# Linear attention with a mixture of experts on one core: bank reads first in each step, key and query sums a step later, expert weights on another queue, a new order in the tail

### What does this kernel compute?

```python
def _L0_attn_ref(x, Wq, bq, Wk, bk, Wv, bv, Wo, bo):
    q = (x @ Wq.T + bq).reshape(Bx, Tx, H, D)
    k = (x @ Wk.T + bk).reshape(Bx, Tx, H, D)
    v = (x @ Wv.T + bv).reshape(Bx, Tx, H, D)
    q = jax.nn.elu(q) + 1.0
    k = jax.nn.elu(k) + 1.0
    kv = jnp.einsum('bthd,bthe->bhde', k, v)
    denom = jnp.einsum('bthd,bhd->bth', q, k.sum(axis=1))
    num = jnp.einsum('bthd,bhde->bthe', q, kv)
    out = num / jnp.clip(denom, 1e-06, None)[..., None]
    return out.reshape(Bx, Tx, Cx) @ Wo.T + bo
...
def _L0_ffn_ref(x, Wg, W1, W2):
    logits = xt @ Wg
    probs = jax.nn.softmax(logits, axis=-1)
    topw, topi = jax.lax.top_k(probs, TOP_K)
    topw = topw / jnp.sum(topw, axis=-1, keepdims=True)
    combine = jnp.sum(jax.nn.one_hot(topi, E, dtype=xt.dtype) * topw[..., None], axis=1)
    h = jax.nn.relu(jnp.einsum('nd,edf->enf', xt, W1))
    y = jnp.einsum('enf,efd->end', h, W2)
    out = jnp.einsum('ne,end->nd', combine, y)
...
x = x + _L0_attn_ref(xn, ...) + _L0_ffn_ref(xn, ...)
```

### What does the change do?

In each step of the first part, ScalarE now reads the key, logit and query banks and takes the exponential before its other work; before, the other work stood first. VectorE adds the positive part to keys and queries of a step at the head of the next step. The expert weights are loaded by the queue of SyncE, which also loads x, and no longer by ScalarE's. Means and variances come from VectorE (bn_aggr) and no longer from a chain on GpSimd, and normalizing and turning the next group stand in other steps. The high and low parts of the queries have steps of their own (LEAD, REST). In the tail VectorE scales the next group's queries ahead of an addition that waits for a projection, and the additions stand later. SyncE issues the loads of the second part's first two blocks before the last additions end.

```diff
 
-        WEIGH, SCALE, TURN, SPLIT, PROJECT, ADD = range(6)
-        STEADY = (7, 9, 11, 12, 13, 14)
-        LAST = (6, 9, 10, 11, 15, 16)
+        WEIGH, SCALE, TURN, LEAD, REST, PROJECT, ADD = range(7)
+        STEADY = (7, 8, 10, 11, 12, 13, 14)
+        LAST = (6, 9, 10, 11, 13, 15, 18)
 
...
+            def load_ffn(c):
+                wait(sp, ffn_split, c - 1)
+                e, kind = chunk(c)
+                src = w1_rows[e][:, kind:kind + 1] if kind < HALVES else w2_rows[e][:, 2 * kind - FC:2 * kind - FC + 2]
+                sp.dma_start(wraw[:, c % 2].rearrange("p (a n) -> p a n", n=src.shape[2]), src).then_inc(ffn_raw[c % 2], 16)
...
+            def step(p, ks):
+                for k in ks:
+                    b = STEP * p + k
+                    e = sp.value_load(expert_of[0:1, bass.ds(b, 1)], min_val=0, max_val=E - 1)
+                    load_w1(b, k, 0, e)
+                    load_rows(b, k)
+                    load_w1(b, k, 1, e)
+
+            LAST_LOAD = NT + TILES * (GROUPS - 1) + LAST[ADD] - 2
+
             for at in range(SLOTS):
+                if at == LAST_LOAD + 1:
+                    a_ended(sp)
+                    sp.wait_ge(table_ready, 4)
+                    step(0, range(2))
                 if at % TILES == 0 and at // TILES + 3 < GROUPS:
                     load_x(at // TILES + 3)
+                if at % 2 == 1 and at // 2 + 2 < CHUNKS:
+                    load_ffn(at // 2 + 2)
                 if at < TT and at % 4 == 2:
                     store_w1(at // 8, at % 8 // 4)
...
 
-            a_ended(sp)
-            sp.wait_ge(table_ready, 4)
-
...
-
-            blocks(sp, step)
+            step(0, range(2, STEP))
+            step(1, range(STEP))
+            with sp.Fori(2, BLOCKS // STEP) as p:
+                step(p, range(STEP))
+            step(BLOCKS // STEP, range(BLOCKS % STEP))
...
             def inverse_deviation(n):
 
                 k = n % 2
-                mean, spread = stats[:, k, :, 1::3], stats[:, k, :, 2::3]
-                pool.wait_ge(stats_ready, TILES * (n + 1))
-                pool.tensor_tensor(msum[:, :], mean[:, :, 0], mean[:, :, 1], ALU.add).then_inc(m_step, 1)
-                pool.tensor_tensor(mdiff[:, :], mean[:, :, 0], mean[:, :, 1], ALU.subtract).then_inc(m_step, 1)
-                pool.tensor_tensor(qsum[:, :], spread[:, :, 0], spread[:, :, 1], ALU.add).then_inc(m_step, 1)
-                pool.wait_ge(m_step, M_STEPS * n + 2)
-                pool.tensor_scalar(mdiff[:, :], mdiff[:, :], 0.5, None, ALU.mult).then_inc(m_step, 1)
-                pool.wait_ge(m_step, M_STEPS * n + 3)
-                pool.tensor_scalar(qsum[:, :], qsum[:, :], 1.0 / C, EPS, ALU.mult, ALU.add).then_inc(m_step, 1)
-                pool.tensor_scalar(minus_mean[:, k], msum[:, :], -0.5, None, ALU.mult).then_inc(mean_ready, 1)
-                pool.wait_ge(m_step, M_STEPS * (n + 1))
-                pool.tensor_tensor(msq[:, :], mdiff[:, :], mdiff[:, :], ALU.mult).then_inc(squared, 1)
-                pool.wait_ge(squared, n + 1)
-                pool.tensor_tensor(var_eps[:, :], msq[:, :], qsum[:, :], ALU.add).then_inc(var_ready, 1)
+                pool.wait_ge(moments_ready, TILES * (n + 1))
+                wait(pool, rstd_ready, n)
+                pool.tensor_scalar(var_eps[:, :], moments[:, k, :, 1], EPS, None, ALU.add).then_inc(var_ready, 1)
+                wait(pool, shift_ready, n)
+                pool.tensor_scalar(minus_mean[:, :], moments[:, k, :, 0], -1.0, None, ALU.mult).then_inc(mean_ready, 1)
                 pool.wait_ge(var_ready, n + 1)
                 wait(pool, xn_ready, TILES * (n - 1))
                 pool.tensor_tensor(rstd[:, k], var_eps[:, :], minus_half[:, :], ALU.pow).then_inc(rstd_ready, 1)
                 pool.wait_ge(rstd_ready, n + 1)
                 pool.wait_ge(mean_ready, n + 1)
-                pool.tensor_tensor(shift[:, k], minus_mean[:, k], rstd[:, k], ALU.mult).then_inc(shift_ready, 1)
+                pool.tensor_tensor(shift[:, k], minus_mean[:, :], rstd[:, k], ALU.mult).then_inc(shift_ready, 1)
...
-                if at % TILES == 0 and at // TILES + 2 < GROUPS:
-                    inverse_deviation(at // TILES + 2)
+                if at % TILES == 3 and at // TILES + 3 < GROUPS:
+                    inverse_deviation(at // TILES + 3)
...
             for at in range(SLOTS):
                 n, t = at // TILES, at % TILES
                 s, v = sequence_end(at)
                 w, u = unit(at)
+                if at < TT:
+                    key_parts(at)
+                    copy_logits(at)
+                    query_parts_of(at)
+                    exponential(at)
                 if s is not None and v == 2:
                     copy_sums(s)
                 if s is not None and v == 4:
                     copy_turned(s)
                 if s is not None and v == 8:
                     leading_m(s)
-                g = attention(at, SPLIT)
+                g = attention(at, LEAD)
                 if g is not None:
                     leading_q(g)
                 if w is not None and u == (1 if w < UNITS - 1 else 0):
                     gate_exp(w)
                 if at < TT:
-                    if t == 0 and n + 1 < GROUPS:
-                        normalize(n + 1, 2)
-                    if t == 2 and n + 1 < GROUPS:
+                    if t == 1 and n + 1 < GROUPS:
                         leading_xn(n + 1)
                     if at % 2 == 0:
                         leading_ffn(at // 2)
-                    key_parts(at)
-                    copy_logits(at)
-                    query_parts_of(at)
-                    exponential(at)
-                    if at % 2 == 1 and at // 2 + 2 < CHUNKS:
-                        load_ffn(at // 2 + 2)
-                    if t == 3 and n + 2 < GROUPS:
-                        normalize(n + 2, 0)
+                    if t > 0 and n + 2 < GROUPS:
+                        normalize(n + 2, ((), (0,), (1, 2), (3,))[t])
...
+            def tile_moments(n):
+
+                dve.wait_ge(stats_ready, TILES * (n + 1))
+                wait(dve, var_ready, n - 1)
+                wait(dve, mean_ready, n - 1)
+                for t in range(TILES):
+                    nc.vector.bn_aggr(out=moments[:, n % 2, t, :], in_=stats[:, n % 2, t, :]).then_inc(moments_ready, 1)
...
+                if 0 <= at - 1 < TT:
+                    key_query(at - 1)
                 if last_unit and u == 0:
                     top_values(w)
                     top_experts(w)
...
-                g = attention(at, SPLIT)
+                g = attention(at, REST)
                 if g is not None:
                     rest_of_q(g)
-                if s is not None and v == 8:
-                    rest_of_m(s)
-                for pair in range(2):
-                    g = attention(at, ADD, pair)
-                    if g is not None:
-                        add_attention(g, pair)
+                if at < TT and t == 2 and n + 1 < GROUPS:
+                    rest_of_xn(n + 1)
+                g = attention(at, ADD)
+                if g is not None:
+                    add_attention(g, 0)
+                g = attention(at, SCALE) if at >= TT else None
+                if g is not None:
+                    invert(g)
+                    scale(g)
+                g = attention(at, ADD, 1)
+                if g is not None:
+                    add_attention(g, 1)
                 if s is not None and v == 6:
                     mask_kv(s)
+                if s is not None and v == 9:
+                    rest_of_m(s)
                 if at < TT:
-                    if t == 2 and n + 1 < GROUPS:
-                        rest_of_xn(n + 1)
-                    key_query(at)
-                    if t == 0 and n + 2 < GROUPS:
-                        tile_stats(n + 2, range(TILES - 1, TILES))
-                    if t == 3 and n + 3 < GROUPS:
-                        tile_stats(n + 3, range(TILES - 1))
+                    if t == 2 and n + 3 < GROUPS:
+                        tile_stats(n + 3, range(TILES))
+                        tile_moments(n + 3)
                     if at % 2 == 1:
                         rest_of_ffn(at // 2)
                 if w is not None and not last_unit:
...
                 g = attention(at, WEIGH)
                 if g is not None:
                     weigh(g)
-                g = attention(at, SCALE)
+                g = attention(at, SCALE) if at < TT else None
...
                         pe.wait_ge(xn_split, HALVES * (n + 1))
                     keys_and_queries(at)
-                    if t == 1 and n + 1 < GROUPS:
+                    if t == 0 and n + 1 < GROUPS:
                         turn(n + 1)
                 for pair in range(2):
                     g = attention(at, PROJECT, pair)
```

(61 more changed lines are left out.)

### Where does the old version spend its time?

How to read it: one execution, slowest core, us unless ns; L and a number is a source line. 1 busy time by engine, 2 the same in 40 slices (tenths; PEclk the granted TensorE clock), 3 DMA queues, 4 the chain that set the end, 5 groups by cost and what they waited for, 6 DMA issues and landing times.

```text
span 905.0 us, 19105 instructions
## 1 busy us (share of the span) xinstructions
PE 758.5 (84%) x5548; PEld 718.8 (79%) x5549; DVE 430.7 (48%) x1081; ACT 386.7 (43%) x922; POOL 424.2 (47%) x484
## 2 busy tenths in 40 slices
PE   5676686878786887577599999999999999999992
PEld 4575576767676776456599999999999999999992
DVE  4453557666767667865133333243333334333330
ACT  5666565555554653110043433443443443443441
POOL 5227775726272636600025455454636454544644
PEclk9988889889889988785599999999999999999997
DMA  5325553635364434432579999999999999999973
GB/s 174 99 77 163 167 179 126 195 125 188 116 201 142 160 129 139 149 104 94 188 228 250 261 262 252 247 267 251 267 253 259 248 260 269 239 270 247 267 199 41
DMA packets 86722, 175.33 MB, mean 194 GB/s; under 512 B 10898, under 2 KB 42644, under 8 KB 86676
## 3 DMA queue, kind: packets, MB, share of 16 engines
q1 hardware_dynamic: 52164, 127.64, 43.6%
q0 software_dynamic: 27168, 37.70, 20.5%
q10 hardware_dynamic: 7344, 9.44, 3.8%
HBM read 120.28 MB, written 54.46 MB: 193 GB/s over the span
## 4 chain that ended last, share of the span: by engine, by line
PE 65%; ACT 10%; DVE 9%; issue 6%; DMA 4%; POOL 3%; ACTq 1%; SPq 1%; POOLq 0%; DVEq 0%
PE ps_y L1105 21%; PE ps_h L1105 21%; PE ps_kq L1105 7%; PE ps_o L1105 5%; PE ps_x L1269 4%; PE ps_g L1146 3%; DMA xg<-rows_by_expert 2%; POOL rows_by_expert L550 2%; ACT xa L617 2%; ACT kqf L649 2%; DVE stats L770 1%; PE ps_t L1194 1%; ACT kqf L630 1%; PE ps_o L1211 1%; ACT qs L678 1%
## 5 line engine op out<-in xcount | busy, mean ns | idle before, releaser
L585 POOL DMA_INDIRECT out<-ys,token_u x142 | 220.9, 1555 | 300.1 <-issue 124.0
L1105 PE MATMUL ps_y<-w2s,hts 128*128 x1704 | 220.9, 286 | 0.0
L1105 PE MATMUL ps_h<-xgs,w1b 128*128 128x256 f32 x1704 | 214.5, 282 | 3.0 <-DVE xgs L1076 3.0
L1105 PEld LDWEIGHTS ps_h<-xgs,w1b 128*128 128x128 f32 x1704 | 207.8, 190 | 3.8 <-DVE xgs L1076 3.6
L1105 PEld LDWEIGHTS ps_y<-w2s,hts 128*128 128x128 f32 x1704 | 208.3, 191 | 0.0
L1105 PE MATMUL ps_kq<-wkq,xns 128*128 128x264 f32 (+1 forms) x768 | 127.6, 322 | 69.7 <-ACT logits L644 66.8
L1105 PEld LDWEIGHTS ps_kq<-wkq,xns 128*128 128x128 f32 x768 | 114.1, 215 | 79.5 <-ACT kqf L630 73.5
L550 POOL DMA_INDIRECT rows_by_expert<-xa,slot_u x124 | 128.7, 1038 | 83.1 <-DVE slot_u L858 48.1
L1081 DVE SCALAR_TENSOR_TENSOR hts<-ps_h,hts 128x512 fp32r<-128x512 f32 x142 | 97.4, 686 | 114.3 <-ACT hts L737 114.2
L743 ACT ACTIVATE ys<-ps_y,factor 128x256 f32<-128x256 f32 x142 | 59.6, 471 | 131.6 <-PE ps_y L1105 116.6
L737 ACT ACTIVATE hts<-ps_h 128x512 fp32r<-128x512 f32 x142 | 85.4, 602 | 43.5 <-PE ps_h L1105 43.5
(11 more groups left out here) (158 smaller groups left out, 757.3 us busy)
## 6 DMA issues: line engine op xcount, KB each, us to landing
w1b<-w_split SPq DMA_DIRECT2D x142, 512.0 KB, 5.5
xg<-rows_by_expert SPq DMA_DIRECT2D x71, 266.0 KB, 4.9
wraw<-in_L_ffn_W ACTq DMA_DIRECT2D x32, 256.0 KB, 3.2
w_split<-w1p SPq DMA_DIRECT2D x32, 256.0 KB
xr<-in_L_attn_x SPq DMA_DIRECT2D x32, 256.0 KB, 3.6
out<-xr SPq DMA_DIRECT2D x32, 256.0 KB, 2.1
xt<-in_L_attn_x SPq DMA_DIRECT2D x15, 512.0 KB, 3.9
out<-ys,token_u POOLq DMA_INDIRECT x142, 6.3
```

The source lines that it names most:

```text
L585: pool.indirect_dma_start(out_tokens, bass.IndirectOffsetOnAxis(ap=token_u[:, k, s:s + 1], axis=0), ys[:, k, s], None, compute_op=ALU.add) ...
L1105: ins = nc.tensor.matmul(out, stationary(s_), moving(m_), start=first and i == 0, stop=last and i == len(PASSES) - 1)
```

### What were the times without the change?

| | |
|---|---|
| measured time, median of three | 915.7 us (913.1 to 916.77) |
| time of the profiled execution | 906.75 us |
| its span in the profile | 905.0 us, granted clock 0.914 |
| TensorE busy | 758.5 us, 84% |
| VectorE, ScalarE, GpSimd busy | 430.7, 386.7, 424.2 us |

### Did it help?

Change in run time: -8.8%.

The kernel after takes 833.77 us (median of four, 833.2 to 838.7) against 915.32 us before on the same chip: a ratio of 0.912 (95% interval 0.908 to 0.916). The profiled executions are 831.8 and 905.0 us long.

A forecast was written before the change was run, and what follows sets the result against it. TensorE does most of the work, held up mainly by waits for ScalarE's banks and, in the tail, scaled queries. Gains of 30 + 9 + 6 = 45 us from 915.7 give about 870 us, range 846 to 893 us.

The forecast's parts named there:

- The sum: Whole kernel: gains of 30 us in the steps, 9 in the tail and 6 before the second part, 45 us together.
- nearly all of the arithmetic: Whole kernel: the prediction said the transfers and nearly all of the arithmetic stay.
- Steps, forecast 30 us: First part's steps: half of TensorE's 59.0 us wait for ScalarE to empty the key and logit bank goes, 30 us.
- small new wait: Steps: turning the next group a step earlier shortens the slack behind the query splits and makes a new, smaller wait.
- three links: Steps: ScalarE's other work before the banks, its load waiting for VectorE's split, VectorE's 99.0 us wait for the exponential.
- Tail, forecast 9 us: Tail: scaling ahead of the addition removes 9 us of TensorE's 11.2 us wait in 40 for scaled queries.
- about 7: Tail: VectorE's own work of about 7 us a group sets the pace instead of 8 to 10 us.
- Between tail and second part, forecast 6 us saved: Last addition to second part's first product, 7.3 us: loads now run beneath the tail, saving 6 us.
- Second part, forecast unchanged: Second part: TensorE, busy for 432.05 of 440 us, stays as it is.
- The way to the other side: First part: 16 groups wait about 4 us each for query splits, losing about 64 us; about 935 us, slower chance 0.04.
- the ring: Steps: VectorE waits for ScalarE's exponential, ScalarE for VectorE's split, TensorE for the banks ScalarE then reads late.

### Why was the prediction wrong, step by step?

Forecast were 870 us (846 to 893); measured were 833.8 us, a ratio of 0.912 (0.908 to 0.916). The direction was right, the size was not.

**The main cause of the outcome.** Most of the gain comes from one moved line: VectorE adds the positive part to a step's keys and queries at the head of the next step. In the kernel before, with this alone the time was 858.5 us (ratio 0.941, 0.936 to 0.947), and the 64 steps took 267.6 us from 30 us on against 320.6 before and 267.9 with the whole change. Taken out of the changed kernel it cost 43.7 us (877.5 us). VectorE had stood at each step's exponential and then made its splits late; ScalarE waited for them with the key and query banks unread, and TensorE for the banks. The second cause is the order of the tail, with scaling ahead of an addition and the additions later: with the old order put back alone in the changed kernel, it cost 19.9 us (853.7 us). The statistics by bn_aggr, the moved normalizing and turning and the earlier loads of the second part were not tried one by one.

**The step that failed: TensorE's busy time was held fixed.** The sum took 45 us of idle time out of TensorE's path and left "nearly all of the arithmetic" as it was. The idle time fell by 46.0 us, 34.2 in the steps and 11.8 behind them. But TensorE's busy time fell too, by 18.5 and 9.6 us, with a granted clock of 0.92 and not 0.88 in the steps and of 0.81 and not 0.70 behind them. Those 28.1 us make the miss in the profiles, which show 73.2 us of gain. The medians show 81.5; the other 8 us lie in no profile, since the profiled execution of before was faster than its median. In the steps of before, eleven batches of twelve key and query products took 2.5 to 2.9 us and not about 1.8, each right behind a wait of 4.0 to 6.7 us for the banks; in the changed kernel there were two such batches. That idle time lowers the clock was shown by filling it in the tail: with unused products put where TensorE waits in the old tail, and nothing else changed, the kernel took 898.8 against 913.6 us before (ratio 0.986, 0.979 to 0.993), and the clock from 370 us to the end of the tail was 1.00 and not 0.68. For the steps it is read from the traces and was not tried.

The Trainium skill says in "TensorE: Matmul & The Clock Gate", section "What's actually happening", that "the default state is throttled, and activity releases the throttle". The tails agree: twelve products of a half projection take 2.86 us at a clock of 0.50 (1.2 GHz) behind idle stretches and 1.62 us at 1.00 (2.4 GHz) without them. One stretch of before does not agree, and is shown in the last section.

**Steps, forecast 30 us, measured 52.7.** The forecast took half of TensorE's 59.0 us of waiting for the key and logit bank, and allowed for a small new wait. The idle time fell by 34.2 us, near the forecast, but partly by luck. The wait for the banks fell to 4.4 us, not to half, and other waits came in its place: 14.0 us in one piece behind GpSimd, whose sends of rows stand ahead of the next group's deviations, 13.2 us for the additions before a projection, and 7.2 us for the query splits. Only the last was foreseen. The credit was wrong too. The prediction said that "the change loosens all three links" and put ScalarE's order first. With the sum deferred, the order brings nothing: with the other work ahead of the banks again, the changed kernel took 823.6 us, 10 us less (ratio 0.899, 0.894 to 0.904). Without the deferred sum and with the rest of the change, the wait for the banks was 3.4 us, but the steps ended only 9.5 us earlier than before. The order alone in the kernel before was not run. The load that left ScalarE's program is worth nothing in the changed kernel: back on it, 833.4 us. In the kernel before, VectorE's wait for the exponential (99.0 us) was larger than TensorE's for the banks (59.0 us) and was the root of most of it; the prediction read it as one more link.

The Trainium skill says in "PSUM — Partial Sum Buffer", section "Engine vs sequencer instructions", that the queues of ScalarE and VectorE are strictly first in, first out. By that rule one early wait delays all that stands behind it, and the trace agrees: around 218 us of the kernel before, VectorE waits 2.84 us for the exponential, ScalarE 2.95 us for a split that VectorE makes behind that, and TensorE 4.03 us for the banks that ScalarE reads behind it and behind 3.9 us of other work.

**Tail, forecast 9 us, measured 17.7** up to the last addition. The mechanism, scaling ahead of an addition so that VectorE's own work sets the pace, was right, and the pace came out at 6.73 us a group against the "about 7" of the forecast. The prediction let a low clock eat part of the gain; what happened is the reverse, the clock rose with the shorter waits. With the tail's old order put back in the changed kernel, 14.4 of the extra 20.5 us are busy time at a lower clock, and 6.1 are idle time.

**Between tail and second part, forecast 6 us saved, measured 3.7** (3.7 us are left of 7.3). The first loads of the second part hardly ran beneath the tail. SyncE issues the first at 364.65 us, 1.6 us before the last addition ends, behind the last load of x at 362.92, which waits for a store to free its buffer; the last addition waits 2.48 us for the same load.

**Second part, forecast unchanged:** 461.9 against 461.0 us, as forecast.

**The way to the other side, 935 us, did not happen.** It had the earlier turn of each group wait about 4 us for the query splits, 64 us in all. The changed kernel waits 7.2 us in all for them from 50 to 300 us. The wait is real without the deferred sum: 23.2 us in six waits from 100 to 290 us.

### What carries over to other kernels?

Where three engines hand a tile round in one step, look for the engine that asks in the same step for what another makes last in it, and move that request one step later before reordering anything else; the large wait on an engine off the path can be the root of the smaller wait on the bounding engine. Expect the next engine in line to show once the ring is open: here it was GpSimd, with 14.0 us in one piece. Price an idle stretch of TensorE at more than its length where the granted clock behind it is low: look up how long the same products take behind it and elsewhere, and add the difference. Test the parts of a compound change one by one, since one of them may cost time inside a large gain, as reading the banks first did here.

### What did the runs show of the hardware that was not expected?

Added TensorE work made a kernel faster: 112 unused 128x128 products in a tail of 86 us brought 14.7 us by the medians (ratio 0.986, 0.979 to 0.993) and 8.9 us in the profile of that stretch. And a busy TensorE in the tail of before did not regain the clock at once: behind an idle stretch of 2.80 us, from 420 to 430 us, it was busy for 10.00 of 10 us at 0.50, and the four half projections up to 435.9 us all took the long time.

```profile
419.58 1.97 PE L1194 MATMUL ps_t<-ident,kqf 128*128 128x128 f32 x8 [2.80 <-DVE kqf L913]
```

```profile
420.00:430.00 10.00, 10.00 (x38) 7.91 (x37) 2.77 (x4) 1.17 (x2) 0.00 (x0) 0.50 0.16 55
```

Here activity did not release the low clock, against the sentence quoted above; the measurement decides. What keeps the clock there was not tried.
